# Eight attention heads on one core: high parts turned by three engines, output weights kept stationary, heads unrolled

## The chip, the cores and the metric

One core of a Trainium2 chip runs the whole network as one program. The metric is the device time of one execution in microseconds; less is better.

## The reference, cut to what matters

Four graph layers follow one another on x (8 batches of 1024 nodes, 64 features), each added to x and normalised. The change is in the second one, L1, an attention of eight heads and an output attention over a 0/1 graph:

```python
def gat_layer(x, graph, W, b):
    h = x @ W
    s = jnp.einsum('bnd,bmd->bnm', h, h) * graph
    s = jnp.where(s == 0.0, NEG_INF, s)
    a = jax.nn.softmax(s, axis=2)
    return jnp.einsum('bnm,bmd->bnd', a, h) + b
heads = jax.vmap(lambda W, b: gat_layer(flow_x, graph, W, b))(Wh, bh)   # 8 heads, 64 -> 128
H, B, N, D = heads.shape
cat = jnp.moveaxis(heads, 0, 2).reshape(B, N, H * D)
x = jax.nn.leaky_relu(cat, negative_slope=0.01)
out = gat_layer(x, graph, W_out, b_out)                                 # 1024 -> 64
```

## The kernel before, in words

`layer1` calls `l1_prepare`, `l1_heads` and `l1_output`. `l1_prepare` splits x into a high and a low f16 part, turns them by TensorE and writes the turned parts `XT1` and `XT2` for all batches (each part twice, once in each half of the partitions, by copies of 64 partitions: lines 1071, 1072, 1112, 1113). It also forms W W^T per head (`M12`), and fills `H2`, the sum over heads, with the part of the output that comes from the bias (GpSimd, line 1080).

`l1_heads` works through 64 units, one for each batch b and head h, u = 8b + h. A unit has eight tiles of 128 queries by 1024 keys. For each tile:

- TensorE makes the scores (line 1248, four matmuls of 512 columns into one of two `psS`).
- VectorE adds the mask, takes the row maximum and writes `Z` (`mask`, line 1412), then makes the bias of the exponential (`bias`, line 1422).
- ScalarE takes the exponential with its row sum (`exps`, line 1353) and copies its high f16 part to `Hn` (`high`, line 1363).
- GpSimd subtracts the two for the low part `Ln` (`low`, line 1203).
- SyncE issues one DMA transpose of `Hn` into `EH` and one of `Ln` into `EL` (lines 1184 and 1187): 16 transposes in a unit.

Z, `Hn` and `Ln` are rings of four tiles, so a mask waits for the low part of four tiles before. When four tiles are turned, TensorE multiplies them with the values (`attend`, lines 1264 and 1265; f16 in, f32 out). The row sums become one row of 512 by way of VectorE's `invert` (a reciprocal, line 1439, a rounding to f16, line 1441, and the rest, line 1444) and TensorE's `spread_sums` (line 1276). VectorE scales the result (`scale`, line 1459), TensorE multiplies it by the head's weights (`times_w`, line 1287), ScalarE applies the relu (line 1374), and TensorE multiplies by the output weights (`times_wout`, lines 1292 and 1293: here the features are the stationary operand and the weights, 64 columns, the moving one, eight f32 matmuls for each half unit). VectorE adds that to `H2` (line 1465). GpSimd copies the head's scales and weights from `tab` to `TS` and `TW` (lines 1210 and 1216).

The order is written out by hand: every engine runs its own program of eight steps t = 0..7 a unit, in order. In step t the front of the pipeline works on tile t + 2 (`ahead`), and `behind` hangs the rest of the unit before on fixed steps. On VectorE step 3 holds mask, bias, the copy of GT, and `invert` of the first half; step 7 mask, bias and `invert` of the second. On ScalarE each step holds exponential and high part. The loop body has two units, and 31 rounds.

Of the kernel before, what the change touches and what calls it, by code (L numbers as in the profile page):

```python
# [15 lines left out]
F16 = mybir.dt.float16  # L16
# [6 lines left out]
P = 128  # L23
# [981 lines left out]

def l1_prepare(nc, w, c, X, st):

    with ExitStack() as ctx:
# [4 lines left out]
        bb = m.sb("bb", [P, HEADS, P])  # L1013
        lin = m.sb("lin", [P, D])
        psM = m.ps("psM", [P, HEADS, D])
        psW = m.ps("psW", [P, HEADS, D])
        psC = m.ps("psC", [P, D])
        psX = [m.ps(f"psX{i}", [P, N], F16) for i in range(2)]
        S = {k: m.sem("l1p_" + k) for k in ("x_hi", "x_lo", "m_ps", "m_abs", "m_max", "pow2", "inv", "scale", "ms",
                                            "m_hi", "m_lo", "mask", "bb", "w_ps", "lin", "xt_ps", "xt_act", "xt_dve")}  # L1020
        XP, M12, tab = st["XP"], st["M12"], st["tab"]
        with nc.Block() as block:

            @block.vector
            def _(dve):
                dve.tensor_copy(bb[:, :, :], bh[:, :].unsqueeze(2).broadcast_to([P, HEADS, P])).then_inc(S["bb"], 1)
# [22 lines left out]
                dve.tensor_scalar(out=lin[:, :], in0=psC[:, :], scalar1=SLOPE, scalar2=None, op0=ALU.mult)\  # L1049
# [25 lines left out]
            def _(pool):  # L1075
                pool.wait_ge(S["m_abs"], 2)
                pool.partition_all_reduce(top[:, 1, :], top[:, 0, :], P, bass.bass_isa.ReduceOp.max)\
                    .then_inc(S["m_max"], 1)
                pool.wait_ge(S["lin"], 1)
                pool.tensor_copy(st["H2"][:, :, :, :].rearrange("p t b f -> p (t b) f"),  # L1080
                                 lin[:, :].unsqueeze(1).broadcast_to([P, NT * B, D])).then_inc(S["mask"], 1)

            @block.tensor
            def _(pe):
# [4 lines left out]
                pe.wait_ge(S["bb"], 1)  # L1089
# [17 lines left out]
            def _(act):  # L1107
                act.wait_ge(S["m_ps"], 1)
                act.activation(Ms[:, :, :], psM[:, :, :], ACT.Abs).then_inc(S["m_abs"], 1)
                for b in range(B):  # L1110
                    act.wait_ge(S["xt_ps"], b + 1)
                    act.activation(st["XT1"][D:P, b, :], psX[b % 2][0:D, :], ACT.Copy).then_inc(S["xt_act"], 1)
                    act.activation(st["XT1"][0:D, b, :], psX[b % 2][0:D, :], ACT.Copy).then_inc(S["xt_act"], 1)

def l1_heads(nc, c, st):

    U = B * HEADS  # L1120
    RING = 4
    with ExitStack() as ctx:
        m = Mem(nc, ctx)
        XT1, XT2, XP, M12, H2, tab = (st[k] for k in ("XT1", "XT2", "XP", "M12", "H2", "tab"))
        neg = c["neg"]
        TS = [m.sb(f"TS{q}", [P, 2]) for q in range(2)]
        TW = [m.sb(f"TW{q}", [P, TAB]) for q in range(2)]
# [27 lines left out]
        def bh(u):
            return (u // HEADS, u % HEADS)

        def ahead(u, q, t, last):

            return (u, q, t + 2) if t < NT - 2 else None if last else (u + 1, 1 - q, t - NT + 2)  # L1160

        def phases(eng, unit):

            unit(0, 0, first=True)
            unit(1, 1, second=True)
            with eng.Fori(1, U // 2 - 1) as i:
                unit(2 * i, 0)
                unit(2 * i + 1, 1)
            unit(U - 2, 0)
            unit(U - 1, 1, last=True)  # L1170

        with nc.Block() as block:

            @block.sync
            def _(sp):
                def turn(u, t, first=False):
                    g, half, r = NT * u + t, t // 4, t % 4
                    if r == 0 and not (first and half == 0):
                        if not first:
                            sp.wait_ge(S["o_ps"], 2 * u + half - 1)  # L1180
                            apart(sp, c)
                    sp.wait_ge(S["hi"], g + 1)
# [6 lines left out]
                def unit(u, q, first=False, second=False, last=False):  # L1189
                    for t in range(NT):  # L1190
                        turn(u, t, first)

                phases(sp, unit)

            @block.gpsimd
            def _(pool):
                def low(u, t, first=False):

                    g, half, r = NT * u + t, t // 4, t % 4
                    pool.wait_ge(S["hi"], g + 1)  # L1200
                    if not first or half:
                        pool.wait_ge(lo_turned[r], 16 * (2 * u + half))
# [3 lines left out]
                def stage_scales(u, q, early=False):  # L1206
# [1397 lines left out]
```

## Time and profile before

| | us |
|---|---|
| median of 3 runs (lowest, highest) | 3430.03 (3426.95, 3432.62) |
| the profiled execution, its own time | 3431.64 |
| its span, first to last instruction | 3429.9 |
| first and last mask of the heads (start) | 1164.5, 2625.1 |

The span is that of one profiled execution; a row of a timeline gives the start, the duration, the engine and the line, and in square brackets how long the engine had been idle and what ended that. A name before the arrow is written, names behind it are read.
### The profile page before, as it was taken

To read this page: it belongs to the slowest core of one execution; us is meant where nothing else is said; L and a number is where in the kernel's file an instruction comes from. 1 tells how busy PE (TensorE), PEld (TensorE's weight loads), DVE (VectorE), ACT (ScalarE), POOL (GpSimd) and SP (SyncE) were. 2 spreads that over 40 slices of the span, in tenths; PEclk is the share of its full clock that TensorE was granted. 3 is DMA by queue.
4 is the path that set the end of the run, shared out by engine and by line. 5 is a ranking of instruction groups with operands and counts; after the bars stand their busy time and mean duration, and the time that the engine had idled before them with its cause. 6 is when DMAs were issued, how large, how long until landed. Compare 5 with 4: busy or idle time off the path is not lost. (4 is left out here: it accounts for less than half of the span.)

```text
span 3429.9 us, 57614 instructions
## 1 busy us (share of the span) xinstructions
PE 2828.0 (82%) x14852; PEld 1472.3 (43%) x14852; DVE 2511.8 (73%) x4206; ACT 2390.2 (70%) x2995; POOL 1979.6 (58%) x1051
## 2 busy tenths in 40 slices
PE   8884666666687599999999999999997886894996
PEld 5562111111144355555555555555554454453553
DVE  1255999999933778888888888888886898325666
ACT  1234888888832688888888888888886675223665
POOL 1004999999910477777777777777775001003655
PEclk9566999999955699999999999999999998895998
DMA  4103777777710399999999999999997000000000
GB/s 147 29 24 92 209 210 206 207 208 209 208 48 13 67 178 183 183 183 184 183 183 183 183 183 183 183 185 183 183 183 142 1 0 26 2 1 16 7 3 25
DMA packets 1141872, 431.27 MB, mean 126 GB/s; under 512 B 1104368, under 2 KB 1105456, under 8 KB 1141040
## 3 DMA queue, kind: packets, MB, share of 16 engines
q1 hardware_dynamic: 1141808, 430.47, 58.6%
q8 instruction: 33, 0.54, 0.1%
q14 instruction: 31, 0.25, 0.0%
HBM read 153.48 MB, written 6.29 MB: 47 GB/s over the span
## 5 line engine op out<-in xcount | busy, mean ns | idle before, releaser
L1203 POOL TENSOR_TENSOR Ln<-Z,Hn 128x1024 f16<-128x1024 f32 x512 | 1093.5, 2136 | 349.6 <-ACT Hn L1363 345.7
L1412 DVE CUSTOM_DVE_ANT_0 Z<-psS,neg 128x1024 f32<-128x1024 f32 x512 | 625.1, 1221 | 170.4 <-PE psS L1248 147.5
L1353 ACT ACTIVATE Z<-Z,nb,TS 128x1024 f32<-128x1024 f32 x512 | 630.6, 1232 | 128.8 <-DVE nb L1422 127.6
L724 POOL TENSOR_TENSOR X<-elu,cc 128x1024 f32<-128x1024 f32 x256 | 611.3, 2417 | 39.2 <-DVE elu L786 17.7
L1363 ACT ACTIVATE Hn<-Z 128x1024 f16<-128x1024 f32 x512 | 541.2, 1057 | 53.3 <-ACT Z L1353 39.3
L1248 PE MATMUL psS<-XT,GT 128*128 (+1 forms) x2048 | 528.5, 381 | 4.3 <-DVE mx L1412 1.5
L1264 PE MATMUL psAtt<-EH,XP 128*128 128x512 f16 x1024 | 391.5, 382 | 62.8 <-DMA EL<-Ln 60.7
L1265 PE MATMUL psAtt<-EL,XP 128*128 128x512 f16 x1024 | 390.8, 382 | 0.0
L807 ACT ACTIVATE elu<-v,aggP 128x1024 f32<-128x1024 f32 x256 | 294.1, 1149 | 89.8 <-DVE v L778 83.2
L741 PE MATMUL psB<-BS,SEL 128*128 (+1 forms) x512 | 162.4, 400 | 235.1 <-DVE v L778 217.5
L778 DVE SCALAR_TENSOR_TENSOR v<-hT,aggP,psB 128x1024 f32<-128x1024 f32 x256 | 325.5, 1271 | 25.2 <-PE psB L741 24.8
L786 DVE SCALAR_TENSOR_TENSOR elu<-psXe,elu 128x1024 f32<-128x1024 f32 x256 | 312.9, 1222 | 30.1 <-ACT psXe L812 23.7
L750 PE MATMUL psA<-X,SUM 128*64 128x512 f32 x1024 | 286.6, 640 | 3.6 <-POOL X L724 2.8
L812 ACT ACTIVATE psXe<-v,aggP 128x1024 f32<-128x1024 f32 x256 | 281.5, 1100 | 0.0
L1248 PEld LDWEIGHTS psS<-XT,GT 128*128 128x128 f16 x2048 | 190.2, 100 | 178.4 <-issue 10.5
L741 PEld LDWEIGHTS psB<-BS,SEL 128*128 (+1 forms) x512 | 30.3, 98 | 468.1 <-issue 362.5
L190 POOL TENSOR_TENSOR X<-X,mean 128x512 f32<-128x512 f32 x16 | 24.8, 1547 | 344.4 <-DVE mean L152 344.4
L1264 PEld LDWEIGHTS psAtt<-EH,XP 128*128 (+1 forms) x1024 | 100.4, 98 | 272.0 <-issue 167.4
L2197 POOL TENSOR_TENSOR add_Z<-add_Z,add_up 128x1024 f32<-128x1024 f32 x64 | 150.8, 2362 | 97.7 <-ACT add_up L2348 97.6
L1292 PE MATMUL psY<-TW,OT 128*128 128x64 f32 x1024 | 197.8, 275 | 7.2 <-ACT yr L1374 5.7
L1293 PE MATMUL psY<-TW,yr 128*128 128x64 f32 x1024 | 198.0, 275 | 0.0
L1292 PEld LDWEIGHTS psY<-TW,OT 128*128 128x128 f32 x1024 | 159.1, 191 | 47.0 <-ACT yr L1374 39.9
(312 smaller groups left out, 4943.9 us busy)
## 6 DMA issues: line engine op xcount, KB each, us to landing
cc<-coef_rows SPq DMA_DIRECT2D x512, 256.0 KB, 3.9
EH<-Hn SPq DMA_TRANSPOSE x512, 3.3
EL<-Ln SPq DMA_TRANSPOSE x512, 3.3
adjT<-in_adjT SPq DMA_DIRECT2D x1, 4096.0 KB, 20.0
adjn<-in_adj SPq DMA_DIRECT2D x8, 512.0 KB, 3.7
xTi<-in_xT SPq DMA_DIRECT2D x4, 512.0 KB, 8.1
adjT<-adjH SPq DMA_DIRECT2D x1, 2048.0 KB, 9.6
xT_batch<-in_xT SPq DMA_DIRECT2D x8, 256.0 KB, 3.7
```

The lines of the kernel that those rows point to most:

```text
L724: pool.tensor_tensor(out=y[:, k, :], in0=el[:, k, :], in1=cc[:, k, :], op=ALU.mult)\
L778: dve.scalar_tensor_tensor(out=v[:, k % RING, :], in0=st["hT"][:, b, :], scalar=st["aggP"][:, b, bass.ds(j, 1)], in1=psB[:, :], op0=ALU.su ...
L786: dve.scalar_tensor_tensor(out=el[:, k, :], in0=psX[k % 2][:, :], scalar=-1.0, in1=el[:, k, :], op0=ALU.add, op1=ALU.min).then_inc(S["elu" ...
L807: act.activation(el[:, k % RING, :], v[:, k % RING, :], ACT.Relu, bias=agg).then_inc(S["relu"], 1)
L1203: pool.tensor_tensor(out=Ln[:, r, :], in0=Z[:, r, :], in1=Hn[:, r, :], op=ALU.subtract)\
L1248: last = pe.matmul(psS[t % 2][:, cols(hf, HALF)], GT[q][:, cols(t)], xt[:, b, cols(hf, HALF)], start=start, stop=not start)
L1264: pe.matmul(psA[:, :], XP[:, j, b, :], EH[half][:, j, :], start=(j == 0), stop=False)
L1265: last = pe.matmul(psA[:, :], XP[:, j, b, :], EL[half][:, j, :], start=False, stop=(j == NT - 1))
L1292: pe.matmul(psY[:, cols(t, D)], OT[:, cols(t)], TW[q][:, WLIN:WLIN + D], start=True, stop=False)
L1353: act.activation(Z[:, r, :], Z[:, r, :], ACT.Exp, bias=nb[:, r:r + 1], scale=TS[q][:, 0:1], accum_out=rs[q][:, t:t + 1]).then_inc(S["exps" ...
L1363: act.activation(Hn[:, r, :], Z[:, r, :], ACT.Copy).then_inc(S["hi"], 1)
L1412: dve.tensor_tensor_reduce(out=Z[:, r, :], in0=psS[t % 2][:, :], in1=neg[:, t, :], scale=1.0, scalar=LOWEST, op0=ALU.add, op1=ALU.max, acc ...
```

## The change

- **High parts.** Of the eight tiles of a unit, ScalarE makes the high part of six (1, 2, 3, 5, 6, 7) and GpSimd that of two (0 and 4), ahead of its low part. The high parts of tiles 5 and 7 are turned by TensorE (`turn_high`, eight transposes into `psG`) and copied to `EH` by VectorE (`evict_high`); SyncE issues the other 14 transposes of a unit.
- **Output weights.** `times_wout` has the weights as the stationary operand and 512 nodes as the moving one: two f32 matmuls of 64 columns, one into the lower and one into the upper half of the partitions of `psY`. So the sum over heads stays transposed, in `H2T`, and `add_h2` adds 512 columns where it added 256. A new function `l1_rows` turns `H2T` back after the heads and folds its halves (64 f32 matmuls, eight copies).
- **Row sums.** The first rounding of `invert` goes to ScalarE (`sums_high`); VectorE keeps the reciprocal, one step earlier for the first half, and the rest (`sums_low`).
- **Loop.** Eight heads are unrolled in the body; the first and the last batch stand outside it. The head's weights are read from `tab` where they lie, so GpSimd's copies go.
- **Features.** `l1_prepare` makes one copy of the turned parts per batch (128 partitions), stores it in DRAM, and SyncE loads each batch's `XT1` and `XT2` from there during the heads (four loads for every four units). The fill of `H2` goes; the bias's part is added at head 0.

```diff
@@ l1_prepare
+            def _(sp):
+                for b in range(B):
+                    sp.wait_ge(S["xt_dve"] if b % 2 else S["xt_act"], b // 2 + 1)
+                    sp.dma_start(st["xT_rows"][cols(b), :], XTt[:, b, :]).then_inc(stored[b], 16)
...
-                for b in range(B):
+                for b in range(1, B, 2):
                     dve.wait_ge(S["xt_ps"], b + 1)
-                    dve.tensor_copy(st["XT2"][D:P, b, :], psX[b % 2][D:P, :]).then_inc(S["xt_dve"], 1)
-                    dve.tensor_copy(st["XT2"][0:D, b, :], psX[b % 2][D:P, :]).then_inc(S["xt_dve"], 1)
+                    dve.tensor_copy(XTt[:, b, :], psX[b % 2][:, :]).then_inc(S["xt_dve"], 1)
...
-                for b in range(B):
+                for b in range(0, B, 2):
                     act.wait_ge(S["xt_ps"], b + 1)
-                    act.activation(st["XT1"][D:P, b, :], psX[b % 2][0:D, :], ACT.Copy).then_inc(S["xt_act"], 1)
-                    act.activation(st["XT1"][0:D, b, :], psX[b % 2][0:D, :], ACT.Copy).then_inc(S["xt_act"], 1)
+                    act.activation(XTt[:, b, :], psX[b % 2][:, :], ACT.Copy).then_inc(S["xt_act"], 1)
@@ l1_heads
+    BY_PE = (5, 7)
+    BY_POOL = (0, 4)
+    BY_ACT = (1, 2, 3, 5, 6, 7)
...
+                    if t not in BY_PE:
+                        wait_high(sp, u, t)
+                        apart(sp, c)
+                        sp.dma_start_transpose(EH[half][:, :, cols(r)], Hn[:, r, :]).then_inc(hi_turned[r], 16)
...
+                def high(u, t):
+                    pool.wait_ge(S["exps"], NT * u + t + 1)
+                    wait_high_free(pool, u, t)
+                    apart(pool, c)
+                    pool.tensor_copy(Hn[:, t % 4, :], Z[:, t % 4, :]).then_inc(S["hi_pool"], 1)
...
+                    for t in range(NT):
+                        if t in BY_POOL:
+                            high(HEADS * b + k, t)
+                        low(HEADS * b + k, t)
...
+                def turn_high(u, t):
+                    n = BY_PE.index(t)
+                    wait_high(pe, u, t)
...
+                    for j in range(NT):
+                        last = pe.transpose(psG16[:, cols(j)], Hn[:, t % 4, cols(j)], c["ident16"][:, :])
+                    last.then_inc(S["e_ps"], 1)
...
+                def times_wout(i, k):
+                    pe.wait_ge(S["y"], i + 1)
+                    pe.matmul(psY[0:D, :], tab[:, k, WLIN:WLIN + D], OT[:, :], start=True, stop=True)
+                    pe.matmul(psY[D:P, :], tab[:, k, WOUT:WOUT + D], yr[:, :], start=True, stop=True)\
+                        .then_inc(S["h2_ps"], 1)
...
+                def sums_high(i):
+                    act.wait_ge(S["rinv32"], i + 1)
+                    reach(act, S["r_ps"], i)
+                    act.activation(r16[:, 0, :], rinv[:, :], ACT.Copy, scale=SUM_SCALE).then_inc(S["rinv_hi"], 1)
...
                         if new:
                             exps(*new)
-                            high(new[0], new[2], first and t < 2)
+                            if new[2] in BY_ACT:
+                                high(HEADS * new[0] + new[1], new[2])
...
+                        if t == 3 and there(u):
+                            sums_high(2 * u)
...
+                        if t == 7 and there(u):
+                            sums_high(2 * u + 1)
...
+                def evict_high(u, t):
+                    dve.wait_ge(S["e_ps"], len(BY_PE) * u + BY_PE.index(t) + 1)
+                    reach(dve, S["o_ps"], 2 * u)
+                    apart(dve, c)
+                    dve.tensor_copy(EH[1][:, :, cols(t % 4)], psG16.rearrange("p (j n) -> p j n", n=P))\
+                        .then_inc(S["e_hi"], 1)
...
-                    dve.wait_ge(S["rinv32"], i + 1)
-                    dve.scalar_tensor_tensor(out=r16[:, 0, :], in0=rinv[:, :], scalar=SUM_SCALE, in1=rinv[:, :],
-                                             op0=ALU.mult, op1=ALU.max).then_inc(S["rinv_hi"], 1)
+
+                def sums_low(i):
                     dve.wait_ge(S["rinv_hi"], i + 1)
                     dve.scalar_tensor_tensor(out=r16[:, 1, :], in0=rinv[:, :], scalar=SUM_SCALE, in1=r16[:, 0, :],
                                              op0=ALU.mult, op1=ALU.subtract).then_inc(S["rinv"], 1)
...
+                        if t == 2 and there(u):
+                            invert(2 * u, k % 2, 0)
+                        if t == 3 and there(u + 1):
+                            g_copy(u + 1, (k + 1) % 2)
+                        if t == 3 and there(u):
+                            sums_low(2 * u)
...
+                        if t in BY_PE and there(u):
+                            evict_high(u, t)
+                        if t == 6 and there(u):
+                            copy_sums(2 * u)
+                            invert(2 * u + 1, k % 2, 1)
+                        if t == 7 and there(u):
+                            sums_low(2 * u + 1)
...
+def l1_rows(nc, c, H2T, H2):
...
+                    for t in range(NT):
+                        last = pe.matmul(ps[b % 4][:, t, :], H2T[:, b, cols(t)], FOLD[:, :], start=True, stop=True)
...
+                for b in range(1, B, 2):
+                    dve.wait_ge(turned, b + 1)
+                    dve.tensor_copy(H2[:, :, b, :], ps[b % 4][:, :, :]).then_inc(by_dve, 1)
```

How the instructions stand now is shown at two places. First VectorE in steps 2 to 4 of a unit, before (`ISA Z,mx` is a mask, L1422 its bias, L1439 to L1444 are `invert`):

```order
L1422 TENSOR_SCALAR nb<-mx,TS 128x1
L1412 ISA Z,mx<-psS,neg 128x1024
L1412 ISA mx 128x1
L1422 TENSOR_SCALAR nb<-mx,TS 128x1
L1433 COPY GT<-psG 128x1024
L1439 RECIPROCAL rinv<-rs 128x4
L1441 SCALAR_TENSOR_TENSOR r<-rinv 128x4
L1444 SCALAR_TENSOR_TENSOR r<-rinv,r 128x4
L1412 ISA Z,mx<-psS,neg 128x1024
```

The same place after the change (L1450 mask, L1457 bias, L1480 reciprocal, L1484 `sums_low`):

```order
L1457 TENSOR_SCALAR nb<-mx,tab 128x1
L1478 ISA
L1480 RECIPROCAL rinv<-rs 128x4
L1447 REGISTER_ALU
L1450 ISA Z,mx<-psS,neg 128x1024
L1450 ISA mx 128x1
L1457 TENSOR_SCALAR nb<-mx,tab 128x1
L1468 COPY GT<-psG 128x1024
L1483 REGISTER_ALU
L1484 SCALAR_TENSOR_TENSOR r<-rinv,r 128x4
L1447 REGISTER_ALU
L1450 ISA Z,mx<-psS,neg 128x1024
```

The reciprocal moved up a step, the first of the two roundings left VectorE, and the second stands where it stood, ahead of the mask of step 4.

Second, ScalarE in steps 2 to 4 before (L1353 exponential, L1363 high part, L1374 relu):

```order
L1353 ACTIVATE Z,rs<-Z,nb,TS 128x1024
L1363 ACTIVATE Hn<-Z 128x1024
L1374 ACTIVATE yr<-psY,TW 128x512
L1353 ACTIVATE Z,rs<-Z,nb,TS 128x1024
L1363 ACTIVATE Hn<-Z 128x1024
L1353 ACTIVATE Z,rs<-Z,nb,TS 128x1024
```

And after (L1390 exponential, L1398 high part, L1408 `sums_high`, L1413 relu):

```order
L1390 ACTIVATE Z,rs<-Z,nb,tab 128x1024
L1413 ACTIVATE yr<-psY,tab 128x512
L1390 ACTIVATE Z,rs<-Z,nb,tab 128x1024
L1398 ACTIVATE Hn<-Z 128x1024
L1408 ACTIVATE r<-rinv 128x4
L1390 ACTIVATE Z,rs<-Z,nb,tab 128x1024
```

One high part (tile 4) left ScalarE, and `sums_high` stands behind the exponential and the high part of the tile whose bias VectorE writes in the same step.

## Rows read from the trace of the kernel before

**Rows 1.** One line of the program, L1412 (the mask): durations, first and last start.

```profile
L1412 DVE CUSTOM_DVE_ANT_0 Z<-psS,neg x512: 1208/1224/1226, 1164.5 to 2625.1; 128x1024 f32<-128x1024 f32 x171
```

**Rows 2.** Stretch: busy us (x instructions) of PE, PEld, DVE, ACT, POOL; clock; DMA share.

```profile
1353.00:1536.00 183.00, 174.76 (x1119) 97.11 (x1116) 156.86 (x307) 160.46 (x217) 140.49 (x80) 1.00 0.97 183
```

**Rows 3.** DMA queues, 1170 to 2628 us: packets, MB, share of 16 engines.

```profile
q1 hardware_dynamic: 1073529, 266.63, 97.1%
```

**Rows 4.** Who waited for whom, 1353 to 2451 us: us in total, times, longest.

```profile
DVE Z L1412 <- PE psS L1248: 101.4, 125, 1.7
...
PE psAtt L1264 <- DMA EL<-Ln: 35.6, 70, 1.1
```

**Rows 5.** Groups by line, 1353 to 2451 us (48 units): busy us, mean ns.

```profile
L1203 POOL TENSOR_TENSOR Ln<-Z,Hn 128x1024 f16<-128x1024 f32 x384 | 820.2, 2136 | 256.0 <-ACT Hn L1363 255.1
...
L1441 DVE SCALAR_TENSOR_TENSOR r<-rinv 128x4 f16<-128x4 f32 x96 | 110.1, 1146 | 3.3
...
L1374 ACT ACTIVATE yr<-psY,TW 128x512 f32<-128x512 f32 x96 | 64.4, 670 | 0.0
...
L1444 DVE SCALAR_TENSOR_TENSOR r<-rinv,r 128x4 f16<-128x4 f32 x96 | 42.0, 437 | 3.3
```

**Rows 6.** Timeline of DVE and ACT, 1202 to 1208 us: start, us, engine, line.

```profile
1202.97 0.68 DVE L1459 TENSOR_TENSOR OT<-psAtt,Rs 128x512 f32<-128x512 f32 x1
...
1203.56 0.41 DVE L1465 TENSOR_TENSOR H<-H,psY 128x256 f32<-128x256 f32 x1
1203.89 1.22 DVE L1412 CUSTOM_DVE_ANT_0 Z<-psS,neg 128x1024 f32<-128x1024 f32 x1
...
1205.15 0.21 DVE L1422 TENSOR_SCALAR nb<-mx,TS 128x1 f32<-128x1 f32 x1
1205.34 1.23 DVE L1412 CUSTOM_DVE_ANT_0 Z<-psS,neg 128x1024 f32<-128x1024 f32 x1
1205.41 1.23 ACT L1353 ACTIVATE Z<-Z,nb,TS 128x1024 f32<-128x1024 f32 x1
...
1206.77 1.06 ACT L1363 ACTIVATE Hn<-Z 128x1024 f16<-128x1024 f32 x1
...
1207.73 1.23 ACT L1353 ACTIVATE Z<-Z,nb,TS 128x1024 f32<-128x1024 f32 x1
```

**Rows 7.** The same timeline, around one `invert`: POOL and DVE.

```profile
1199.18 2.15 POOL L1203 TENSOR_TENSOR Ln<-Z,Hn 128x1024 f16<-128x1024 f32 x1
...
1200.23 1.11 DVE L1441 SCALAR_TENSOR_TENSOR r<-rinv 128x4 f16<-128x4 f32 x1
```

**Rows 8.** Timelines of PE: the first layer, and the heads at 1374 us.

```profile
701.79 0.60 PE L741 MATMUL psB<-BS,SEL 128*128 x2 [0.71 <-DVE v L778]
702.32 1.08 PE L750 MATMUL psA<-X,SUM 128*64 128x512 f32 x4
...
1374.17 0.43 PE L1292 MATMUL psY<-TW,OT 128*128 128x64 f32 x2
...
1376.00 0.19 PE L1234 MATMUL psG<-M,XT 128*128 x1
...
1377.36 0.61 PE L1276 MATMUL psR<-ident,r 128*128 128x128 f16 x8
```

**Rows 9.** Groups by line, whole span: a POOL cast, a small ACT operation.

```profile
L585 POOL CAST adjH<-adjT 128x1024 f16<-128x1024 f32 x8 | 9.3, 1210 | 24.2 <-DMA adjT<-in_adjT 24.2
...
L214 ACT ACTIVATE std<-var 128x16 f32<-128x16 f32 x16 | 3.4, 214 | 7.3 <-DVE var L163 7.3
```

**Rows 10.** Timeline at the two ends of the heads.

```profile
1156.30 1.02 ACT L1113 ACTIVATE XT<-psX 64x1024 f16<-64x1024 f16 x1
...
2638.89 0.38 PE L1264 MATMUL psAtt<-EH,XP 128*128 128x512 f16 x1 [3.12 <-DMA EL<-Ln]
...
2651.13 0.42 DVE L1465 TENSOR_TENSOR H<-H,psY 128x256 f32<-128x256 f32 x1 [4.06 <-PE psY L1293]
2652.47 3.89 ACT L1529 ACTIVATE out_Z<-H 128x1024 f32<-128x1024 f32 x4 [3.43 <-PEq L59]
```

More of the change, by code:

```diff
@@ L1153, in l1_heads, with there @@
         lo_turned = [m.sem(f"l1_lo_turned{r}") for r in range(RING)]
[L1155 to L1160, printed above, removed]
-        def phases(eng, unit):
[L1164 to L1170, printed above, removed]
+        def there(u):
+            return not isinstance(u, int) or 0 <= u < U
@@ new lines, in shifted, with ahead @@
+        def shifted(b, k, n):
+            return (b + (k + n) // HEADS, (k + n) % HEADS)
+        def ahead(b, k, t):
+            b2, k2 = (b, k) if t < NT - 2 else shifted(b, k, 1)
+            return (b2, k2, (t + 2) % NT) if there(HEADS * b2 + k2) else None
+        def phases(eng, unit):
+            for k in range(HEADS):
+                unit(0, k)
+            with eng.Fori(1, B - 1) as b:
+                for k in range(HEADS):
+                    unit(b, k)
+            for k in range(HEADS):
+                unit(B - 1, k)
@@ L1392, in unit @@
                             g_high(u + 1)
[L1393 removed]
+                        if t == 2 and there(u - 1):
+                            relu(2 * u - 2, k1)
+                        if t == 3 and there(u):
+                            sums_high(2 * u)
+                        if t == 6 and there(u - 1):
+                            relu(2 * u - 1, k1)
+                        if t == 7 and there(u):
+                            sums_high(2 * u + 1)
                 g_high(0)
[L1396 to L1398 removed]
+                exps(0, 0, 0)
@@ L1399, in _, with mask @@
+                exps(0, 0, 1)
+                high(0, 1)
                 phases(act, unit)
-                for t in range(NT):
-                    behind(U, 0, t)
+                unit(B, 0)
             @block.vector
             def _(dve):
-                def mask(u, q, t, early=False):
-                    g, r = NT * u + t, t % RING
+                def mask(b, k, t):
+                    g, r = NT * (HEADS * b + k) + t, t % RING
                     dve.wait_ge(S["scores"], g + 1)
-                    if not early:
-                        dve.wait_ge(S["lo"], g - 3)
+                    reach(dve, S["lo"], g - 3)
@@ L1482, in unit @@
+                def unit(b, k):
+                    u = HEADS * b + k
+                    b1, k1 = shifted(b, k, -1)
+                    b2, k2 = shifted(b, k, -2)
                     for t in range(NT):
-                        new = ahead(u, q, t, last)
+                        new = ahead(b, k, t)
                         if new:
-                            mask(*new, early=first and t < 2)
+                            mask(*new)
                             bias(*new)
-                        behind(u, q, t, first, second)
@@ L1488, in unit @@
-                        if not last:
-                            if t == 1:
-                                g_low(u + 1)
-                            if t == 3:
-                                g_copy(u + 1, 1 - q)
-                        if t == 3:
-                            invert(2 * u, q, 0, first)
-                        if t == 6:
-                            copy_sums(2 * u, first)
-                        if t == 7:
-                            invert(2 * u + 1, q, 1)
+                        if t == 0 and there(u - 1):
+                            scale(2 * u - 2)
```

401 lines of the change are left out of this document (207 added, 194 removed).

## The prediction

> **What bounds the kernel now.** I began with the mask's row [rows 1]: its 512 tiles start between 1164.5 and 2625.1 us, so a unit of eight takes 1460.6 / 511 x 8 = 22.87 us, and 64 units make 43% of the span. The heads repeat one pattern, so the change is priced per unit and multiplied by 64. Next the busy table of one stretch [rows 2]: per unit TensorE is busy 174.76 / 183 x 22.87 = 21.8 us at clock 1.00, ScalarE 20.1, VectorE 19.6, GpSimd 17.6; and the DMA engines have a share of 0.97, all of it transposes [rows 3]. So two resources are nearly full: TensorE, and the transposes, 16 of them in 0.97 x 22.87 = 22.2 us, 1.39 each. The waits say who is early [rows 4]: TensorE waits for turned tiles (35.6 us in 48 units), and VectorE for TensorE's scores (101.4 us, 2.1 a unit). VectorE is therefore not the bound now: it has 2 to 3 us to give.
>
> One cost on VectorE is not work. The two roundings of `invert` handle 4 elements a partition and take 1146 and 437 ns in the mean [rows 5]. The timeline shows why [rows 7]: L1441 starts at 1200.23 and ends at 1201.34, where GpSimd's subtraction, begun at 1199.18, ends (1201.33). A rounding with both inputs in the on-chip memory stands until GpSimd's running operation is over; free, it takes about 0.16.
>
> **TensorE and the transposes: relief.** 14 transposes x 1.39 = 19.5 us a unit, 2.8 less. `times_wout` takes 1376.00 - 1374.17 = 1.83 us for half a unit [rows 8]. Its new form stands in the first layer: L750, two f32 matmuls of 64 columns by 512 into the two halves, 1.08 us together. Saved: 2 x 0.75 = 1.5 a unit. Added: two lots of eight transposes, at most 0.61 each by L1276 (eight of the same size): 1.2. TensorE comes to 21.8 - 1.5 + 1.2 = 21.5. If these two were still the bound, the unit would take some 21.5.
>
> **ScalarE** loses two high parts (2 x 0.96, start to next start) and gains two `sums_high`, 0.21 each by the nearest small row [rows 6, 9]: 20.1 - 1.5 = 18.6. **GpSimd** gains two casts of 128 x 1024, by its own row 1.21 each [rows 9], and loses small copies: about 19.5. Neither is a bound. **SyncE** issues two transposes fewer a unit and one load more in the mean, behind the same waits. The longer loop body I price at nothing: the share of 0.97 falls to 19.5 / 25 or so, which leaves the DMA engines room to bring instructions; without that room a turn of the loop would cost a load, seven turns in all.
>
> **VectorE: the part that decides.** Work first, start to start [rows 6]: mask and bias 1.45 (1203.89 to 1205.34), an operation of 512 columns 0.59 (1202.97 to 1203.56), taken as 0.60; the two copies of 1024 f16 elements out of PSUM as 0.60 too. Per unit: 8 x 1.45 = 11.6; ten such operations (two `scale`, two sums copied, two `add_h2`, now of 512, `g_low`, the copy of GT, two `evict_high`) 6.0; two reciprocals 0.4; two `sums_low` 0.3 each, 0.6. Together 18.6.
>
> Then the new wait. In step 3 VectorE writes the bias of tile 5, copies GT, and stands in `sums_low` until ScalarE has done `sums_high`. But ScalarE has that behind the exponential and the high part of tile 5, and the exponential needs the bias just written. So nothing VectorE did earlier helps: from the start of the bias (1205.15) it is 0.26 to the exponential (1205.41), 1.36 to the high part (1206.77), 0.96 to the next slot (1207.73), 0.21 for `sums_high` and some 0.05 back: 2.84 us [rows 6, 9]. Without the wait VectorE would have been through with the bias and one copy in 0.19 + 0.60 = 0.79. The wait is 2.05 us. Step 7 has the same form (tile 1 of the next unit, one `evict_high` as cover). Twice a unit: 4.1 us. Queued behind it is the mask of step 4 or 0, and behind that the whole front of the pipeline.
>
> Two things come on top. ScalarE has a relu ahead of tile 5 (0.67, [rows 5]) and is late by about 0.25 a unit. And `sums_low` meets GpSimd. From the end of the high part of tile 3, ScalarE needs exponential, relu, exponential, high part and `sums_high`, 1.36 + 0.57 + 1.36 + 0.96 + 0.21 = 4.5 us, until `sums_low` may start (the relu counts as 0.67 less the 0.1 by which the high part's 1.06 exceeds its slot of 0.96); GpSimd in that time has a low part, a cast and a low part (2.14 + 1.21 + 2.14 = 5.5, and some 0.2 between operations: 5.7 to 6.0). So it is still busy for 1.2 to 1.5 us. Bounds: 0, and a whole subtraction, 2.1. The first rounding of today waits 1.146 - 0.16 = 0.99. I take 1.2; twice 2.4.
>
> Unit after: 18.6 + 4.1 + 0.25 + 2.4 = **25.35 us** against 22.87. TensorE at 21.5 and the transposes at 19.5 are then idle part of the time, and their relief is worth nothing. Heads: 64 x 2.48 = +159.
>
> **Outside the units.** `l1_prepare` ends with ScalarE's copies of half the partitions, the last at 1157.3 [rows 10]; 16 of them by 1.02 become 4, VectorE's odd batches run beside them; a store and a load through DRAM come in their place, a few us each with the wait. I take -4, between -9 (no store at all) and +3. `l1_rows`: 64 f32 matmuls at a pace of 1.83 / 8 = 0.23 make 14.7; the clock at its start, a last copy of 0.6 and one more change of stage (from 2651.13 + 0.42 to 2652.47 it is 0.9, [rows 10]) bring it to 19, between 16 and 27. The drain: today TensorE waits 3.12 us for the last turned tiles, at 2638.9, 14 us after the last mask; with the queue no longer full I take -8, between 0 and -12. Together +7.
>
> **Sum.** 159 + 7 = +166. The profiled execution took 3431.64, so 3598; the median of the three is 1.6 lower: **3596 us**. For the runs' spread I count less than 0.2% (7 us) either way as no change.
>
> **The rivals.**
>
> A, the forecast: the chain VectorE, ScalarE, VectorE twice a unit and GpSimd's operation behind it. With the unit between 24.7 and 26.0 it gives 3555 to 3640. Chance 0.60.
>
> B, the chain without the port. If GpSimd happens to be idle when `sums_low` comes, the unit takes 18.6 + 4.1 + 0.25 = 22.95, and the sum is 3430 + 5 + 7 = 3442. Against it: GpSimd is busy 77% of the time now and gets more. In between, up to 24.7, lies 3442 to 3555. Chance 0.17, of it 0.03 within 0.2% of now.
>
> C, the whole subtraction each time. The high part of tile 5 ends 0.2 us before `sums_low` may start, and it releases GpSimd's subtraction of that tile. Whenever GpSimd has caught up, that one starts first, and VectorE stands 2.14 - 0.2 = 1.9 us. The unit takes 22.95 + 3.8 = 26.75: 3430 + 248 + 7 = 3685. The Trainium skill's page "SBUF — State Buffer", section "Who interferes with whom", has this as its rule: issue order decides who blocks, and a VectorE operation with two inputs there waits out a GpSimd one that reads there. Rows 7 agree (the ends lie 0.01 apart). Chance 0.14.
>
> D, faster. The transposes and TensorE are what counts, and VectorE's new waits fall into the 2.1 us it spends waiting for scores. The unit is then TensorE's 21.5, and the time 3430 - 88 + 7 = 3349. It decides at 22.87 - 18.6 = 4.3 us: only if wait, lateness and port together stay under that does the unit shorten at all, and the wait alone is 4.1. For it speak the share of 0.97 and TensorE's 21.8, against it that the order of the two queues leaves the wait no cover. The Trainium skill, "TensorEngine Tiling (Array Packing)", section "Key Properties", says that a change of the tiling mode drains TensorE; here that is four changes a unit. The trace has one such place: L741's two matmuls start at 701.79 and L750 follows at 702.32 [rows 8], later than two matmuls of 512 columns need by about 0.1, so TensorE would need up to 0.4 a unit more, and D would come to 3375. Chance 0.07.
>
> E, the two matmuls of 64 columns don't run side by side: TensorE needs 2.1 us more, 23.6, and still fits under 25.35. The forecast stands; with B it would be 3485. Chance 0.02.
>
> **How the numbers follow.** The predicted time is A's. The range takes A whole, the upper two thirds of B, and C: 3465 to 3700; outside are D, the rest of B and C's tail, some 0.18. Faster 0.07, same 0.03, slower 0.90.
>
> **What would show it.** VectorE should wait twice a unit for ScalarE's `sums_high`, about 2 us each, in front of `sums_low`, the largest wait on VectorE; `sums_low` should last over 1 us in the mean; a unit, by the mask's first and last start, 25 us. The DMA share in the heads should fall to about 0.77, TensorE's busy time a unit to 21 of 25. `times_wout` should show its two matmuls at about 1.08 together. The prediction is wrong if the mask's pace is 22 or less, if the wait in front of `sums_low` is short because ScalarE runs it earlier than its place in the queue allows, or if masks wait mostly for scores as they do now.

## The result and the profile after

The changed kernel takes **3594.0 us** (median of 4 runs, 3593.7 to 3600.0) against 3430.5 of the kernel before: a ratio of 1.048, 95% interval 1.046 to 1.050. The prediction said 3596, slower. The profiled execution took 3594.14 us, its span is 3592.4, so 162.5 us longer than the span before.

The mask's row, L1450 now, as [rows 1]:

```profile
L1450 DVE CUSTOM_DVE_ANT_0 Z<-psS,neg x512: 1208/1214/1226, 1155.8 to 2763.8; 128x1024 f32<-128x1024 f32 x171
```

From the first to the last mask it is 1608.0 us instead of 1460.6: 1608.0 / 511 x 8 = **25.17 us a unit** instead of 22.87. These 147.4 us are most of the difference. One stretch of the heads, as [rows 2] (busy us of PE, PEld, DVE, ACT, POOL; then clock, DMA share, GB/s):

```profile
1400.00:1600.00 200.00, 172.24 (x1043) 75.79 (x1040) 158.84 (x301) 144.27 (x213) 149.36 (x80) 1.00 0.86 151
```

Every engine and the DMA engines now have idle time; no resource is full. That points to a chain of waits as the bound. The waits of 1400 to 2600 us, with [rows 4] for the kernel before:

```profile
POOL Ln L1256 <- ACT Hn L1398: 276.0, 191, 5.0
ACT Z L1390 <- DVE nb L1457: 272.7, 99, 5.5
DVE r L1484 <- ACT r L1408: 191.6, 96, 2.1
...
DVE Z L1450 <- PE psS L1291: 6.6, 5, 2.7
...
PE psAtt L1318 <- DMA EL<-Ln: 1.7, 3, 0.8
```

The wait of `sums_low` (L1484) for ScalarE's `sums_high` (L1408) is the largest on VectorE, 191.6 / 96 = 2.00 us each time; then ScalarE waits for VectorE's bias, and GpSimd for ScalarE's high part. The two of [rows 4] are nearly gone: masks wait 6.6 us for scores, TensorE 1.7 us for turned tiles. The groups of the same stretch (busy us, mean ns, idle time before):

```profile
L1450 DVE CUSTOM_DVE_ANT_0 Z<-psS,neg 128x1024 f32<-128x1024 f32 x380 | 461.9, 1215 | 24.6 <-POOL Ln L1256 10.3 <-PE psS L1291 6.6 <-issue 1.0
...
L1484 DVE SCALAR_TENSOR_TENSOR r<-rinv,r 128x4 f16<-128x4 f32 x96 | 118.5, 1234 | 191.6 <-ACT r L1408 191.6
...
L1249 POOL CAST Hn<-Z 128x1024 f16<-128x1024 f32 x96 | 99.6, 1038 | 0.0
```

`sums_low` takes 1234 ns for 4 elements a partition; free, such a rounding takes 0.16 us. The time above that, in which it stands for GpSimd, is called the port wait below. One trip (from VectorE to ScalarE and back) in the timeline (step 7; start, us, engine, line):

```profile
1435.66 0.21 DVE L1457 TENSOR_SCALAR nb<-mx,tab 128x1 f32<-128x1 f32 x1
1435.91 0.69 DVE L1474 COPY EH<-psG 128x1024 f16<-128x1024 f16 x1
1435.93 1.23 ACT L1390 ACTIVATE Z<-Z,nb,tab 128x1024 f32<-128x1024 f32 x1
...
1437.46 1.06 ACT L1398 ACTIVATE Hn<-Z 128x1024 f16<-128x1024 f32 x1 [0.21 <-ACT Z L1390]
1437.80 4.22 POOL L1256 TENSOR_TENSOR Ln<-Z,Hn 128x1024 f16<-128x1024 f32 x2 [0.26 <-POOL Hn L1249]
1438.42 0.19 ACT L1408 ACTIVATE r<-rinv 128x4 f16<-128x4 f32 x1
1438.64 1.30 DVE L1484 SCALAR_TENSOR_TENSOR r<-rinv,r 128x4 f16<-128x4 f32 x1 [2.05 <-ACT r L1408]
1439.87 1.21 DVE L1450 CUSTOM_DVE_ANT_0 Z<-psS,neg 128x1024 f32<-128x1024 f32 x1
```

Bias, exponential, high part, `sums_high`, `sums_low`: one after the other. `sums_low` then stands until the first of GpSimd's two subtractions is over (1437.80 + 2.11 = 1439.91), and the next mask starts there. From the bias to that mask it is 4.2 us, and VectorE works in about 1.1 of it (0.21, 0.69 and the 0.16 of a free rounding).

Outside the units: the first mask comes 8.7 us earlier; from the last mask to the last `add_h2` it is 20.5 us instead of 26.5; and `l1_rows`, which is new, takes this:

```profile
2785.56 27.57 PE L1571 MATMUL rows_ps<-rows_FOLD,H2T 128*128 128x64 f32 x128 [2.12 <-DVE rows_FOLD L1576]
```

From the last add (2784.33) to the output stage's first operation (2814.57) it is 30.2 us, where it was 0.9. The sum: 147.4 - 8.7 - 6.0 + 29.3 = 162.0 of the 162.5.

### The profile page after: what moved, and what is told of

It reads as the page before. It is cut to its first block and busy times, and to the rows that moved or that the text cites. A ratio compares the mean times of both kernels' runs of the same rounds, so it can differ in the third digit from the quotient of the medians.

```text
span 3592.4 us, 55047 instructions
## 1 busy us (share of the span) xinstructions
PE 2859.2 (80%) x14468; PEld 1335.2 (37%) x14468; DVE 2560.3 (71%) x4198; ACT 2264.3 (63%) x2987; POOL 2064.6 (57%) x1051
## 5 line engine op out<-in xcount | busy, mean ns | idle before, releaser
L1390 ACT ACTIVATE Z<-Z,nb,tab 128x1024 f32<-128x1024 f32 x512 | 631.4, 1233 | 376.7 <-DVE nb L1457 375.0
L1450 DVE CUSTOM_DVE_ANT_0 Z<-psS,neg 128x1024 f32<-128x1024 f32 x512 | 622.4, 1216 | 38.1 <-PE psS L1291 15.0
L1291 PE MATMUL psS<-XT,GT 128*128 128x512 f16 x2048 | 533.5, 384 | 81.6 <-DVE mx L1450 71.8
L1398 ACT ACTIVATE Hn<-Z 128x1024 f16<-128x1024 f32 x384 | 405.8, 1057 | 69.1 <-ACT Z L1390 42.5
L741 PE MATMUL psB<-BS,SEL 128*128 (+1 forms) x512 | 162.5, 401 | 235.3 <-DVE v L778 217.5
L1484 DVE SCALAR_TENSOR_TENSOR r<-rinv,r 128x4 f16<-128x4 f32 x128 | 158.6, 1239 | 255.2 <-ACT r L1408 255.2
L1291 PEld LDWEIGHTS psS<-XT,GT 128*128 128x128 f16 x2048 | 178.4, 98 | 327.9 <-DVE mx L1450 84.3
L1335 PE MATMUL psY<-OT,tab 128*128 128x512 f32 x256 | 141.9, 636 | 73.2 <-DVE H2T L1509 63.5
```

Of the source, the lines that this page charges most:

```text
L1291: last = pe.matmul(psS[t % 2][:, cols(hf, HALF)], GT[k % 2][:, cols(t)], X12[k // 4][:, cols(hf, HALF)], start=start, stop=not start)
L1390: act.activation(Z[:, r, :], Z[:, r, :], ACT.Exp, bias=nb[:, r:r + 1], scale=tab[:, k, SCALE_P:SCALE_P + 1], accum_out=rs[k % 2][:, t:t + ...
L1398: act.activation(Hn[:, t % 4, :], Z[:, t % 4, :], ACT.Copy).then_inc(S["hi"], 1)
L1450: dve.tensor_tensor_reduce(out=Z[:, r, :], in0=psS[t % 2][:, :], in1=neg[:, t, :], scale=1.0, scalar=LOWEST, op0=ALU.add, op1=ALU.max, acc ...
```

## Experiments

Theory: the trip to ScalarE and the port wait behind it set the unit; the relief for TensorE and the transposes is real but hidden behind them. Rivals: C (a whole subtraction each time), and that the relief was no relief. The versions e5 to e8, e10 and e11 start from e2. The diffs are cut to what matters (`...` marks a cut). All medians, with a unit's time from the mask's first and last start:

| kernel | us | ratio to before [95%] | unit, us |
|---|---|---|---|
| before | 3430 | 1 | 22.87 |
| the change | 3594.0 | 1.048 [1.046, 1.050] | 25.17 |
| e1, both roundings on VectorE | 3435.1 | 1.001 [1.000, 1.002] | 22.71 |
| e2, `sums_high` ahead of its step | 3418.3 | 0.997 [0.996, 0.998] | 22.40 |
| e3, `sums_low` out of GpSimd's way | 3506.9 | 1.022 [1.020, 1.024] | 23.76 |
| e4, before with the trip | 3767.6 | 1.099 [1.097, 1.100] | 28.21 |
| e5, e2 without the later loads | 3376.4 | 0.985 [0.984, 0.987] | 21.72 |
| e6, e2 with loads by ScalarE | 3407.8 | 0.993 [0.991, 0.995] | 22.28 |
| e7, e2 with all turns by DMA | 3577.7 | 1.043 [1.042, 1.045] | 24.84 |
| e8, e2 without GpSimd's casts | 3490.9 | 1.018 [1.016, 1.020] | 23.54 |
| e9, before with a body of eight heads | 3502.3 | 1.021 [1.019, 1.023] | 24.02 |
| e10, e2 without a loop | 3353.5 | 0.978 [0.977, 0.980] | 21.43 |
| e11, e6 without a loop | 3337.1 | 0.973 [0.971, 0.974] | 21.16 |
| e12, the change without a loop | 3574.3 | 1.042 [1.041, 1.044] | 24.83 |

### The trip: e1 and e2 take it away

e1: `sums_high` leaves ScalarE, and `sums_low` begins with the rounding that VectorE did before.

```diff
 def sums_low(i):
+    dve.wait_ge(S["rinv32"], i + 1)
+    reach(dve, S["r_ps"], i)
+    dve.scalar_tensor_tensor(out=r16[:, 0, :], in0=rinv[:, :], scalar=SUM_SCALE, in1=rinv[:, :],
+                             op0=ALU.mult, op1=ALU.max).then_inc(S["rinv_hi"], 1)
     dve.wait_ge(S["rinv_hi"], i + 1)
...
```

> The changed kernel with one part undone: both roundings of the row sums stand on VectorE again, where sums_low stood, and ScalarE has no sums_high. Theory (round trip VectorE, ScalarE, VectorE): the two waits of 2.0 us a unit go; VectorE's work is 18.6 + 2 x 0.2 and the port costs both roundings 2.6 together, 21.6, so TensorE's 21.5 and VectorE bind together and a unit takes about 22.0 to 22.6: 3594 - 64 x (25.2 - 22.3) = 3410, range 3380 to 3440. Rival (the unit is long because of TensorE's new transposes and their copies, not because of sums_high): 3580 to 3600.

e2 keeps `sums_high` on ScalarE and moves it within its step:

```diff
 new = ahead(b, k, t)
+if t == 3 and there(u):
+    sums_high(2 * u)
+if t == 7 and there(u):
+    sums_high(2 * u + 1)
 if new:
     exps(*new)
...
-if t == 3 and there(u):
-    sums_high(2 * u)
...
-if t == 7 and there(u):
-    sums_high(2 * u + 1)
```

> The changed kernel with sums_high moved ahead of the exponential and the high part of its step on ScalarE; nothing else. The reciprocal it needs was written a step earlier. Theory: VectorE no longer waits for it; one rounding is left that can meet GpSimd (1.1 each), so VectorE needs 18.6 + 2.1 = 20.7 and TensorE's 21.5 binds: a unit of 21.6 to 22.4, 3594 - 64 x 3.2 = 3390, range 3350 to 3420, faster than the kernel before. Rival (the wait only shows where the time is spent, the work of the eight steps is what counts): 3560 to 3600.

e1 gives back 159 us of the 163.5 that the change lost. e2 gives back 176, more than all of it: with four lines moved it is a little faster than the kernel before. In e2 `sums_low` no longer waits for ScalarE and lasts 675 ns, and the old picture is back: masks wait for scores, TensorE for turned tiles (windows, groups and waits of 1400 to 2400 us):

```profile
1400.00:2400.00 1000.00, 924.44 (x5786) 435.51 (x5784) 824.78 (x1664) 803.73 (x1182) 829.19 (x439) 0.98 0.98 168
```

```profile
L1484 DVE SCALAR_TENSOR_TENSOR r<-rinv,r 128x4 f16<-128x4 f32 x88 | 59.4, 675 | 0.0
```

```profile
DVE Z L1450 <- PE psS L1291: 114.0, 97, 7.0
...
PE psAtt L1318 <- DMA EL<-Ln: 52.0, 26, 4.3
```

Both lie in the ranges that were expected, but e2 at the slow end of its own, and e1 for another reason than was expected: its two roundings, 530 and 294 ns in the mean, stand for GpSimd 1.0 us a unit where 2.6 was counted, and the DMA share is 0.98 as in e2. In e2 it is 0.98 again with 14 transposes instead of 16, at 168 GB/s where [rows 2] has 183.

### The two halves of the trip: e3, and the trip alone: e4

e3:

```diff
-dve.scalar_tensor_tensor(out=r16[:, 1, :], in0=rinv[:, :], scalar=SUM_SCALE, in1=r16[:, 0, :],
-                         op0=ALU.mult, op1=ALU.subtract).then_inc(S["rinv"], 1)
+dve.tensor_scalar(out=r16[:, 1, :], in0=psR[:, 0:4], scalar1=0.0, scalar2=None, op0=ALU.mult).then_inc(S["rinv"], 1)
...
```

> The changed kernel, but sums_low reads its input from the accumulation memory and multiplies by 0: the low part of the reciprocal row sums is left out. It still waits for sums_high at the same place, but has no two inputs in the on-chip memory that GpSimd also uses. Theory: the 1.07 us that sums_low stands for GpSimd go, the wait for ScalarE stays: unit 25.2 - 2.1 = 23.1, 3594 - 137 = 3457, range 3440 to 3480. Rival (waiting for GpSimd is cover for something else, ScalarE or the scores): less than half of that, 3520 to 3594.

`sums_low` reads PSUM now and takes 163 ns instead of 1234; its wait for ScalarE stays at 2.0 us:

```profile
L1450 DVE CUSTOM_DVE_ANT_0 Z<-psS,neg 128x1024 f32<-128x1024 f32 x403 | 491.7, 1220 | 57.7 <-PE psS L1291 22.4 <-POOL Ln L1256 15.0 <-issue 8.1
L1484 DVE TENSOR_SCALAR r<-psR 128x4 f16<-128x4 f32 x101 | 16.4, 163 | 200.7 <-ACT r L1408 200.7
```

So the port wait was 1234 - 163 = 1.07 us, and 64 x 2 x 1.07 = 137 us came off VectorE; the time fell by 87. Of the other 50, some 40 went into idle time ahead of the masks: it grew from 24.6 us in 47.5 units (the row of the changed kernel above) to 57.7 in 50.4, from 0.52 to 1.15 us a unit, most of it waiting for scores and for GpSimd. The expectation (the full 137) missed that, once one wait is gone, the next one shows. What the wait for ScalarE costs by itself was not measured: e2 takes it away, but halves the port wait too (0.675 - 0.16 = 0.51 us is left), and is then held up by TensorE and the transposes. So the 176 us don't split into two parts that add up.

e4:

```diff
 behind(u, q, t, first, second)
+if t == 3:
+    sums_high(2 * u, first)
+if t == 7:
+    sums_high(2 * u + 1)
...
-dve.wait_ge(S["rinv32"], i + 1)
-dve.scalar_tensor_tensor(out=r16[:, 0, :], in0=rinv[:, :], scalar=SUM_SCALE, in1=rinv[:, :],
-                         op0=ALU.mult, op1=ALU.max).then_inc(S["rinv_hi"], 1)
```

> The kernel before with one part of the change alone: the first rounding of invert goes to ScalarE, at the end of steps 3 and 7, behind the exponential and the high part of the step. Theory: VectorE's 17.2 us of work get two waits of about 2 (step 3: 2.84 - 0.19 - 0.6 - 0.2 = 1.85, step 7: 2.45), 0.3 to 1 of lateness on ScalarE and 2.1 for the port: 23.5 to 24.3 against 22.87, so 3470 to 3520. Rival (on its own the move is harmless, since VectorE had time to spare): 3420 to 3435.

The direction was right, the size some five times too small: +337 us, where +40 to +90 was expected. GpSimd, which makes no casts here, has caught up with ScalarE and starts the subtraction of the fresh tile just before `sums_low` comes:

```profile
1431.32 0.19 ACT L1381 ACTIVATE r<-rinv 128x4 f16<-128x4 f32 x1
1431.49 2.12 POOL L1203 TENSOR_TENSOR Ln<-Z,Hn 128x1024 f16<-128x1024 f32 x1 [0.67 <-ACT Hn L1363]
1431.54 2.09 DVE L1451 SCALAR_TENSOR_TENSOR r<-rinv,r 128x4 f16<-128x4 f32 x1 [2.90 <-ACT r L1381]
```

GpSimd starts 0.05 us earlier, and the rounding takes 2 us longer than a free one. That is rival C, true of this kernel (2089 ns in the mean over 85) and not of the changed one (1234). In the changed kernel GpSimd is behind by a cast; e8 below bears that out. The rest is the wait for ScalarE, which grew to 268.4 / 85 = 3.2 us; that this comes from its eight high parts was not tried.

### Was the relief worth anything: e7 and e8

Both start from e2, whose trip is hidden. e7:

```diff
-BY_PE = (5, 7)
+BY_PE = ()
...
-reach(pe, S["e_hi"], len(BY_PE) * (u - 1))
+if BY_PE:
+    reach(pe, S["e_hi"], len(BY_PE) * (u - 1))
```

> The version with the sums ahead of ScalarE's other steps, and all 16 transposes of a head by DMA again (TensorE turns none, VectorE evicts none). If TensorE's turns relieve the queue: 16 transposes at 1.43 us are 22.9, and the long heads stay, 24.3 to 24.8 us a head, 3530 to 3570. If the queue was not what set the heads: VectorE and TensorE get shorter, 21.8 to 22.4, 3375 to 3413.

e8:

```diff
-BY_POOL = (0, 4)
-BY_ACT = (1, 2, 3, 5, 6, 7)
+BY_POOL = ()
+BY_ACT = tuple(range(8))
...
```

> The version with the sums ahead of ScalarE's other steps, and all eight high parts of a head by ScalarE (GpSimd casts none). ScalarE gets 2 x 1.06 us more, about 20.2 us a head, GpSimd 2 x 1.04 less. If GpSimd's two casts are worth little, as SyncE's queue sets the heads: 22.3 to 22.9 us a head, 3410 to 3445. If ScalarE's lateness decides again, as in the kernel before with the trip: over 24, over 3510.

Without TensorE's turns 159 us are lost, without GpSimd's casts 73. In e7 TensorE waits 137.4 us for turned tiles in 1000 us, in e2 52.0. So TensorE's turns are worth their place in e2. In the changed kernel neither part was taken out, so that the trip hides them there is argued: the unit of 25.17 is above e7's 24.84, and no resource is full. e7 came out 8 us above what was expected, e8 in between its two cases. In e8 ScalarE is late by 0.9 us at most, but often (54.9 us of waiting), and the port wait is longer (e8, 1400 to 2400 us):

```profile
L1485 DVE SCALAR_TENSOR_TENSOR r<-rinv,r 128x4 f16<-128x4 f32 x84 | 140.2, 1669 | 55.0 <-ACT r L1408 54.9
```

1669 ns where e2 has 675: as in e4, a GpSimd without casts is more often in VectorE's way. So a part of the 73 us is not relief of ScalarE, and how large it is was not tried.

### Why e2 isn't faster: e5, e6, e9 to e12

In e2, by the first mask of each head, 32 of 63 heads take 20.4 to 21.4 us and 19 take 23.5 to 27.7. Two suspects stand in SyncE's queue: the four loads of XT at every fourth head, and a gap where the loop's body ends, 1881.2 to 1886.5 here (columns as above):

```profile
1876.88 1.26 SPq L1227 DMA_TRANSPOSE EH<-Hn  x1
1878.32 2.85 SPq L1230 DMA_TRANSPOSE EL<-Ln  x2
1886.47 2.48 SPq L1217 DMA_DIRECT2D XT<-xT_rows  x4
```

e5 drops the loads after the first batch's:

```diff
-if k == 0:
+if k == 0 and isinstance(b, int) and b == 0:
     stage(b, 1)
-if k == 4 and (not isinstance(b, int) or b < B - 1):
-    stage(b + 1, 0)
...
```

> The version with the sums ahead of ScalarE's other steps, and the features loaded for the first batch alone (every later batch works on those of the first: the four loads of 128 KB in SyncE's queue at every fourth head are left out). In the version with the loads most heads take 20.5 us and some 24 to 30, 22.40 on average. Theory L, the loads hold up the transposes behind them in the queue: the long heads go, but for one at each end of the loop's body, the mean is 20.7 to 21.0 and the time 3305 to 3340. Rival I, the long heads come from elsewhere (the end of a body of eight heads, which every engine has to fetch): still 22.2 to 22.5 a head, 3400 to 3425. In between both have a part.

e6 takes `stage` out of SyncE's program and issues its loads in ScalarE's, one pair in step 1 and one in step 5:

```diff
+if t in (1, 5) and k == 0 and there(u):
+    stage(b, 1, t // 4)
+if t in (1, 5) and k == 4 and (not isinstance(b, int) or b < B - 1):
+    stage(b + 1, 0, t // 4)
 if new:
     exps(*new)
...
```

> The version with the sums ahead of ScalarE's other steps, and the same loads, issued by ScalarE in two pairs instead of by SyncE between the transposes. L, if it is their place in SyncE's queue (its issue of four takes 2.5 to 3.2 us in each four heads): 20.7 to 21.2 us a head, 3310 to 3345. L, if it is their data (512 KB in four heads, 3 us at the 168 GB/s of that stretch): 21.3 to 21.8, 3345 to 3385. Rival I: no change, 3400 to 3425; if ScalarE's issue makes its own steps late, slower than that.

The loads cost 42 us in all, and about 10 of that by their place in SyncE's queue. e5 lies between its two theories, so both have a part, and much of the long heads comes from elsewhere. e6 lies in its rival's range (no change, 3400 to 3425); both ranges of theory L, by which the loads make the long heads, were missed. e9 puts only the body of eight heads into the kernel before:

```diff
-with eng.Fori(1, U // 2 - 1) as i:
-    unit(2 * i, 0)
-    unit(2 * i + 1, 1)
+for u in range(2, HEADS):
+    unit(u, u % 2)
+with eng.Fori(1, U // HEADS - 1) as i:
+    for k in range(HEADS):
+        unit(HEADS * i + k, k % 2)
+for u in range(U - HEADS, U - 2):
+    unit(u, u % 2)
...
```

> The kernel before, unchanged but for its loop: a body of eight heads (and eight heads written out ahead of it and behind it) in place of a body of two, and one increment that waits ahead of GpSimd's two copies. In the version with all 16 transposes by DMA a head took 24.9 us on average where the kernel before, with the same 16, takes 22.9; the loads explain 0.65 of that. Theory, the long body costs the rest (a stretch at each end of the body in which SyncE's queue issues nothing): 23.5 to 24.2 us a head, 3470 to 3515. Rival, the length of the body costs nothing: 22.8 to 23.0, 3425 to 3440.

e10, e11 and e12 write out all 64 heads of e2, of e6 and of the change:

```diff
-for k in range(HEADS):
-    unit(0, k)
-with eng.Fori(1, B - 1) as b:
+for b in range(B):
     for k in range(HEADS):
         unit(b, k)
-for k in range(HEADS):
-    unit(B - 1, k)
```

> The version with the sums ahead of ScalarE's other steps, with all 64 heads written out, no loop. Theory, the ends of the body cost 3 to 5 us each (SyncE's queue issues nothing for 4.7 to 5.7 us there): seven of them go, and with them what follows of each, 21.5 to 21.9 us a head instead of 22.40, 3360 to 3390. Rival, every head has to be fetched once when it is written out, where a loop fetches it once in eight: no gain or slower, 3410 to 3500.

> The same without a loop, with the loads issued by ScalarE, as in the run in which that brought 10 us. By the theory of the run without a loop: 10 us less than it, 3350 to 3380; by its rival: 3400 to 3490.

> The changed kernel with all 64 heads written out and nothing else changed. In its profile every eighth head takes 27.7 us where the others take 24.9; if the body's end is all of that, its seven ends go, 7 x 2.8 = 20 us: 3565 to 3582, and the heads' mean 24.8 to 24.9. If the port wait and the wait for ScalarE shift as well when nothing disturbs them: below 3560. If written-out heads cost fetching: 3594 or more.

All four came out on the side of the theory; e10 and e11 gained 7 and 13 us more than its ranges. e9 costs 72 us. At one turn of its loop VectorE is idle for 4.98 us, 4.2 of them with scores that were ready (1539.17 + 1.03 = 1540.20), and SyncE's queue, which issues every 1.4 us, is empty from 1544.75 to 1550.12:

```profile
1539.17 1.03 PE L1254 MATMUL psS<-XT,GT 128*128 x4 [0.75 <-issue]
1539.26 0.16 DVE L1450 SCALAR_TENSOR_TENSOR r<-rinv,r 128x4 f16<-128x4 f32 x1
...
1543.16 1.59 SPq L1191 DMA_TRANSPOSE EL<-Ln  x1
1544.40 1.23 DVE L1418 CUSTOM_DVE_ANT_0 Z<-psS,neg 128x1024 f32<-128x1024 f32 x1 [4.98 <-issue]
...
1550.12 1.25 SPq L1188 DMA_TRANSPOSE EH<-Hn  x1
```

The DMA view of 1400 to 2400 us shows what the engines fetch meanwhile. The kernel before, whose packets are all its transposes:

```profile
DMA packets 738284, 183.36 MB, mean 183 GB/s; under 512 B 738284, under 2 KB 738284, under 8 KB 738284
...
q1 hardware_dynamic: 738284, 183.36, 96.6%
```

And e9:

```profile
q1 hardware_dynamic: 688942, 171.11, 102.1%
q8 instruction: 66, 1.08, 0.4%
q14 instruction: 81, 0.66, 0.2%
```

e10, all written out:

```profile
q8 instruction: 50, 0.82, 0.4%
q14 instruction: 54, 0.44, 0.1%
```

The kernel before has no packet of the kind "instruction" there, e9 has 147. So in these 1000 us a body of two heads isn't fetched at all, and one of eight is. The packets alone don't cost the time: e10 has 104 of them and is the faster for it. What it lacks is the jump back. The changed kernel shows what happens there. Its loop has six rounds (batches 1 to 6), so five jumps, and from batch 1 on exactly the first heads of batches 2 to 6 take 27.6 to 27.9 us, where the others take 24.9 (in e9 the same five take 28.9 to 30.4, the others 23.8). At each of the five TensorE stands 1.5 to 2.0 us ahead of the body's first scores, waiting for nothing that the trace shows, and VectorE is idle for 2.3 to 2.7 us ahead of the mask for these scores. The second of them:

```profile
1765.26 1.03 PE L1291 MATMUL psS<-XT,GT 128*128 128x512 f16 x4 [1.82 <-issue]
...
1769.45 1.23 DVE L1450 CUSTOM_DVE_ANT_0 Z<-psS,neg 128x1024 f32<-128x1024 f32 x1 [2.69 <-POOL Ln L1256]
```

From batch 1 on e12 has no such heads. That the engines wait for code is argued from this and the packets; no row shows which packet ended a standstill. The Trainium skill, "Runtime: NRT & Kernel Launch", section "Instruction fetch mechanics", says that code is read ahead in order only, and that a jump to a place not held forces a fetch before the engine goes on; the standstills of 1.5 to 2.0 and 4.98 us agree.

What a jump costs depends on who is full: 2.8 us each in the changed kernel, whose queue has slack, and up to (3418.3 - 3353.5) / 5 = 13 in e2, whose transposes must catch up. The changed kernel's five jumps make 14 of the 20 us that e12 gains. The rest is spread: a head inside the loop takes 24.93 us where e12 has 24.77, and why was not tried. The expectation counted seven ends of 2.8 us, so its 20 came out by luck. (The kernel before makes thirty rounds of two units, not 31 as said above, and its trace shows no such long heads.) e11 is the fastest version, 3337.1 us, 2.7% below the kernel before; there TensorE and the DMA engines are both full:

```profile
1400.00:2400.00 1000.00, 981.77 (x6282) 469.96 (x6280) 880.90 (x1808) 874.20 (x1287) 900.23 (x476) 1.00 1.07 182
```

## Why the prediction was right, point by point

- **The trip.** Named, placed and sized: 2.05 us predicted, 2.00 measured, twice a unit, and the largest wait on VectorE. e2 shows it from the other side: the same work, with `sums_high` ahead of its step, is 176 us faster (with the port wait halved as well).
- **The port wait.** 1.2 taken, 1.07 measured (e3). GpSimd's cast, 1.21 by its row, takes 1.04, which leaves GpSimd less far behind.
- **The unit.** 25.35 predicted. 4.0 and 2.1 of the measured 25.17 are the two waits; the rest, 19.0, stands against 18.6 + 0.25.
- **The loop's body, priced at nothing: wrong, 20 us.** The step said that a DMA share under 1 leaves room to bring instructions, and counted seven turns. There are five jumps back, and with a share of 0.86 each still costs 2.8 us. In e12 the unit is 24.83, so the loop costs 0.34 a unit. The share was the wrong thing to look at. By chance these 0.34 fill the 0.36 by which port and trip were set too high.
- **`l1_rows`, the mis-sized term.** 19 predicted, with 27 as the end of the range; measured 29.3. The step took a pace of 0.23 us a matmul from TensorE at full clock, and a slow start. The granted clock never rose (2785 to 2813, columns as before):

```profile
2785.30:2813.00 27.70, 27.44 (x128) 27.38 (x128) 2.28 (x4) 2.39 (x4) 0.00 (x0) 0.50 0.00 1
```

  0.50 is the lower level, 1.2 GHz, and 27.57 / 64 = 0.43 us a matmul is nearly twice the 0.23 assumed. TensorE was busy all the time; ahead of it, from 2778 to 2785, it had been busy 3.08 of 7 us at a granted clock of 0.97. Why it stayed low wasn't tried.
- **Front and drain.** -4 and -8 predicted, -8.7 and -6.0 measured.
- **DMA share.** 0.77 predicted, 0.86 measured: the bytes fell as said (with the loads), but a byte holds its engine longer: 0.97 / 183 per GB/s before, 0.86 / 151 after, 7% more. Why is open. It cost nothing here; in e2, where the share is 0.98 at 168 GB/s, no run separates what it costs.
- **`times_wout` side by side**, against rival E. The second half starts 0.01 us behind the first, and both are over after 1.08:

```profile
2758.07 0.64 PE L1339 MATMUL psY<-OT,tab 128*64 128x512 f32 x1
2758.08 0.64 PE L1340 MATMUL psY<-yr,tab 128*64 128x512 f32 x1
2758.55 0.59 PE L1339 MATMUL psY<-OT,tab 128*64 128x512 f32 x1
2758.56 0.59 PE L1340 MATMUL psY<-yr,tab 128*64 128x512 f32 x1
```

- **The rivals.** B fell, since `sums_low` takes 1234 ns; and its price was too low, as e3 shows: even without the port the unit is 23.76, not 22.95. C is real, in e4. D fell because the trip has no cover, as its own argument against it said. Its time was too low as well: with the trip hidden, e2 reached 3418 and not 3349 or 3375. D left out the loads (42 us by e5) and the loop (65 us by e10); e11, without the loop, is below both.

That the sum was right to 2 us is partly luck, since errors cancel: heads 12 us less than predicted, front and drain 3 less, `l1_rows` 10 more.

## What to carry to other kernels

Before moving a small operation to an emptier engine, follow that engine's queue: if the operation stands there behind work that needs what the sender just produced, the sender waits for all of that work (2.0 us here), and the same move a few lines earlier took that wait away (e2). Price a relief on a resource only together with what would bind next, and test it with that bound hidden: TensorE's turns, worth 159 us in e2, don't show in the time of the changed kernel. A longer loop body can have a price at each turn; here it was larger where the DMA queue was full (13 against 2.8 us).

## What was not expected of the hardware

- With a body of eight heads the DMA queues carry instruction packets (147 in 1000 us of e9), and engines stand at the jump back: TensorE 1.5 to 2.0 us at each of the changed kernel's five jumps, VectorE 4.98 us at one of e9's. With two heads no such packet appears. Writing out all 64 heads is faster by 20 to 71 us (e12, e10, e11).
- The DMA engines' busy share doesn't measure what they move: 0.97 at 183 GB/s before, 0.98 at 168 in e2, 1.07 at 182 in e11.
- The granted clock stayed at 0.50 through 27.7 us in which TensorE was busy 99% of the time.
- In e4 GpSimd's subtraction starts 0.05 us before VectorE's rounding, and the rounding takes 2.09 us; free, it takes 0.16.
